# Down weights laid out through DRAM in four transfers, and slot rows interleaved over the partitions

## The edit

The split down weights are stored to two DRAM tensors, in two transfers, and read back from there into the layout of the groups, in two more. On the host the 44 routed blocks of the down weights are put in another order, so that a partition's row in DRAM is cut into experts and inner columns by plain strides; the dense down products find their block by `down_place`. In the groups, the down product of 128 rows takes every second row of a slot (HS = SL // 128 = 2) as its stationary operand, so that a partition of the result holds two neighbouring rows, and a store writes 1024 contiguous bytes where it wrote 512.

```diff
@@ -61,6 +61,7 @@
 N_LAST = N_GROUPS + NGR
 NI = N_LAST + DM * RB - N_SHARED
 XB = 4
+HS = SL // 128
 ZR = NT * SL // (128 * ST)
 ZL = ZR // (NC - 3)
 ZF = ZR - ZL * (NC - 3)
@@ -270,7 +271,7 @@
         s_idx = sem("places_found")
         s_rz, s_zero = sem("zero_rows_made"), sem("slot_rows_cleared")
         s_scat = [sem(f"rows_scattered_{k}") for k in range(8)]
-        s_wd = sem("down_weights_moved")
+        s_wm, s_wd = sem("down_weights_in_memory"), sem("down_weights_moved")
         s_xl = [sem(f"slot_rows_loaded_{k}") for k in range(XB)]
         s_ya, s_yv = sem("slot_rows_by_scalar"), sem("slot_rows_by_vector")
         s_yst = [sem(f"slot_rows_stored_{k}") for k in range(XB)]
@@ -382,6 +383,7 @@
             return slice(0, EI) if grouped(n) else slice(0, 128)
 
         xs = nc.dram_tensor("slot_rows_in", (NT * SL, 2 * D), F16, kind="Internal").ap()
+        wm_hi, wm_lo = (nc.dram_tensor(f"down_weights_{k}", (128, RR * D), F16, kind="Internal").ap() for k in ("high", "low"))
         ys = nc.dram_tensor("slot_rows_out", (NT * SL, D), F32, kind="Internal").ap()
         xs_z = xs.rearrange("(k p i) d -> k p i d", p=128, i=ST)
 
@@ -449,15 +451,14 @@
             pieces(NP // WB - 1)
 
             sp.wait_ge(s_wsplit, NP)
+            for dst, src in ((wm_hi, w_hi), (wm_lo, w_lo)):
+                sp.dma_start(dst, src[:, 2 * WC:2 * WC + RR * D]).then_inc(s_wm, 16)
             sp.wait_ge(s_pv, NC * CB)
             sp.wait_ge(s_xb, NC)
-            for dst, src in ((wd_hi[:, :], w_hi), (wd_lo, w_lo)):
-                to = dst.rearrange("p (q x d) -> p q x d", q=NS, x=SE)
-                down_rows = src[:, 2 * WC:2 * WC + RR * D].rearrange("p (q m d) -> p q m d", q=NS, m=SB)
-                for x_ in range(SE):
-                    for m_ in range(SB):
-                        sp.dma_start(to[m_:m_ + SB * (SR - 1) + 1:SB, :, x_, :],
-                                     down_rows[SR * x_:SR * x_ + SR, :, m_, :]).then_inc(s_wd, 16)
+            sp.wait_ge(s_wm, 32)
+            for dst, src in ((wd_hi[0:EI, :], wm_hi), (wd_lo[0:EI, :], wm_lo)):
+                rows_ = src.rearrange("p (m c) -> (p m) c", m=SB).rearrange("(x h) (q d) -> h q x d", h=EI, d=D)
+                sp.dma_start(dst.rearrange("h (q x d) -> h q x d", q=NS, x=SE), rows_).then_inc(s_wd, 16)
 
             def store_dense(m):
                 sp.wait_ge(s_fin, m + 1)
@@ -472,8 +473,8 @@
                     sp.wait_ge(s_ya, g // 2 + 1)
                 else:
                     sp.wait_ge(s_yv, g // 2 + 1)
-                sp.dma_start(ys[g * CT:(g + 1) * CT, :].rearrange("(s p) d -> p s d", p=128),
-                             y_b[g % XB][:, :, :]).then_inc(s_yst[g % XB], 16)
+                sp.dma_start(ys[g * CT:(g + 1) * CT, :].rearrange("(i p h) d -> p i h d", p=128, h=HS),
+                             y_b[g % XB][:, :, :].rearrange("p (i h) d -> p i h d", h=HS)).then_inc(s_yst[g % XB], 16)
 
             def store_sparse(c):
                 sp.wait_ge(s_xo, CB * (c + 1))
@@ -1693,9 +1694,12 @@
             def dense_item(m, j):
                 return m * RB + j + (N_LAST - N_SHARED if m * RB + j >= N_SHARED else 0)
 
+            def down_place(block):
+                return block if block >= RR else block % SB * NS + block // SB
+
             def down(n, block, start=False, stop=False):
                 wait_low(pe, n)
-                split_product(bank(6), bass.ds(2 * WC + block * 128, 128), h_hi[:, n % 2, :], h_lo[:, n % 2, :],
+                split_product(bank(6), bass.ds(2 * WC + down_place(block) * 128, 128), h_hi[:, n % 2, :], h_lo[:, n % 2, :],
                               start, stop).then_inc(s_d, 1)
 
             def y_transpose(m):
@@ -1728,13 +1732,14 @@
                 g, k = n - N_GROUPS, n % 2
                 wait_low(pe, n)
                 if g == 0:
-                    pe.wait_ge(s_wd, 16 * 2 * SE * SB)
+                    pe.wait_ge(s_wd, 32)
                 if g < 2:
                     pe.wait_ge(s_sx, SC)
                 wait(pe, s_yv if k else s_ya, g // 2)
                 for q in range(CB):
                     out_ = slot_bank(k)[:, q * 128:(q + 1) * 128]
-                    h, l = (st[0:EI, k, q * 128:(q + 1) * 128] for st in (h_hi, h_lo))
+                    first = q // HS * SL + q % HS
+                    h, l = (st[0:EI, k, first:first + HS * 127 + 1:HS] for st in (h_hi, h_lo))
                     cols = bass.ds(firsts[q * 128 // SL], D)
                     t.matmul(out_, h, wd_hi[0:EI, cols], start=True, stop=False)
                     t.matmul(out_, l, wd_hi[0:EI, cols], start=False, stop=False)
@@ -1840,6 +1845,7 @@
     rows_g = np.concatenate([np.asarray(L0_ffn_Wg).reshape(NE * EI, D)[columns], np.asarray(L0_ffn_Sg), pad])
     rows_u = np.concatenate([np.asarray(L0_ffn_Wu).reshape(NE * EI, D)[columns], np.asarray(L0_ffn_Su), pad])
     rows_d = np.concatenate([np.asarray(L0_ffn_Wd).transpose(0, 2, 1).reshape(NE * EI, D)[order], np.asarray(L0_ffn_Sd).T, pad])
+    rows_d[:RR * 128] = rows_d[:RR * 128].reshape(NS, SB, 128, D).transpose(1, 0, 2, 3).reshape(RR * 128, D)
     w_all = np.concatenate([rows_g.T, rows_u.T, rows_d.reshape(RB, 128, D).transpose(1, 0, 2).reshape(128, RB * D)], 1)
```

## What the kernel has to compute

```python
x = x + _L0_xattn_ref(_layernorm(x), ctx, ctx, mask, Wq, bq, Wk, bk, Wv, bv, Wo, bo)   # 16 heads of 8
# _L0_ffn_ref on _layernorm(x), E = 64, I = 88, TOP_K = 8, S_I = 176
def _mlp(x, gw, uw, dw):
    return jax.nn.silu(x @ gw.T) * (x @ uw.T) @ dw.T
rw = _route(x, gate_w, gate_bias)                  # (T, E), eight nonzero weights a row
expert_out = jax.vmap(lambda gw_, uw_, dw_: _mlp(x, gw_, uw_, dw_))(Wg, Wu, Wd)
routed = jnp.einsum('eth,te->th', expert_out, rw)
out = (routed + _mlp(x, Sg, Su, Sd))               # added to x
```

## The kernel as it stood

| | |
|---|---|
| time, median of 3 (lowest, highest) | 1070.3 us (1068.52, 1077.26) |
| the profiled execution: its time, its span | 1076.28 us, 1074.5 us |
| TensorE matmul busy | 845.3 us (79%) |
| VectorE, ScalarE, GpSimd busy | 693.3, 548.1, 598.9 us |
| chain that ended last, by line | SPq L459 22%, DMA xrow<-slot_rows_in 6% |
| HBM read, written | 25.12 MB, 44.04 MB |

### Its profile

One profiled execution on the slowest core, in us unless ns is written; L12 is line 12 of the kernel. 1 busy time (PEld: TensorE's weight loads), 2 busy tenths in 40 slices (PEclk: granted clock), 3 DMA queues, 4 the chain that ended last, 5 costly groups with the idle time before them and its releaser, 6 DMA issues.

```text
span 1074.5 us, 23777 instructions
## 1 busy us (share of the span) xinstructions
PE 845.3 (79%) x8125; PEld 527.8 (49%) x8125; DVE 693.3 (65%) x1400; ACT 548.1 (51%) x1022; POOL 598.9 (56%) x690
## 2 busy tenths in 40 slices
PE   5989889888889878999300077788889999999997
PEld 2565555555545443544200077777765444444453
DVE  2447676677676799977100057663357888888887
ACT  3555455555544554554200045555556666666664
POOL 6154564665647577777300034444448778788762
PEclk9989899899888999999755589999999999999998
DMA  4071643625101122222100179889941111111110
GB/s 139 13 206 50 174 126 98 181 79 149 50 9 42 35 61 59 61 54 59 19 11 11 22 165 194 198 195 200 199 116 37 36 52 37 38 45 45 45 27 20
DMA packets 179747, 90.16 MB, mean 84 GB/s; under 512 B 89216, under 2 KB 174400, under 8 KB 179648
## 3 DMA queue, kind: packets, MB, share of 16 engines
q1 hardware_dynamic: 171456, 72.08, 28.3%
q0 software_dynamic: 8192, 16.79, 5.5%
HBM read 25.12 MB, written 44.04 MB: 64 GB/s over the span
## 4 chain that ended last, share of the span: by engine, by line
PE 41%; SPq 23%; issue 9%; POOL 7%; DVE 7%; DMA 7%; ACT 5%; POOLq 0%; ACTq 0%; DVEq 0%
SPq L459 22%; DMA xrow<-slot_rows_in 6%; PE ps L1479 6%; PE ps L1660 5%; PE ps L1662 5%; PE ps L1661 5%; POOL k_st L664 3%; PE ps L1722 2%; PE ps L1458 2%; PE ps L1432 2%; PE ps L1723 2%; PE ps L1724 2%; PE ps L1465 1%; PE ps L1398 1%; PE ps L1386 1%
## 5 line engine op out<-in xcount | busy, mean ns | idle before, releaser
L889 ACT ACTIVATE v_z<-ps 128x512 f32<-128x512 f32 (+1 forms) x256 | 152.6, 596 | 286.0 <-PE ps L1724 169.0
L664 POOL TENSOR_TENSOR k_st<-w_in,q_st 128x512 f16<-128x512 f32 (+1 forms) x140 | 162.2, 1159 | 243.9 <-ACT q_st L895 216.6
L895 ACT ACTIVATE q_st<-w_in 128x512 f16<-128x512 f32 (+1 forms) x256 | 159.7, 624 | 47.1 <-DVE w_in L1231 42.5
L1216 DVE TENSOR_TENSOR w_in<-v_z,ps 88x512 f32<-88x512 f32 (+1 forms) x80 | 54.7, 684 | 190.2 <-PE ps L1724 172.4
L1722 PE MATMUL ps<-xrow,w_hi 128*88 128x256 f16 x256 | 71.7, 280 | 128.5 <-DMA xrow<-slot_rows_in 110.7
L608 POOL DMA_INDIRECT slot_rows_in<-xrow,idx x128 | 132.4, 1035 | 37.6 <-issue 37.1
L1209 DVE TENSOR_TENSOR v_z<-v_z,ps 128x512 f32<-128x512 f32 x176 | 120.4, 684 | 45.7 <-PE ps L1662 38.7
L1660 PE MATMUL ps<-x2t_hi,w_hi 128*128 128x512 f16 x384 | 146.6, 382 | 0.3 <-DVE w_in L1216 0.3
L1661 PE MATMUL ps<-x2t_lo,w_hi 128*128 128x512 f16 x384 | 146.5, 382 | 0.0
L1662 PE MATMUL ps<-x2t_hi,w_lo 128*128 128x512 f16 x384 | 146.3, 381 | 0.0
L675 POOL DMA_INDIRECT stage<-slot_rows_out,idx x128 | 128.3, 1002 | 31.3 <-issue 27.0
(11 more groups left out here) (204 smaller groups left out, 1785.2 us busy)
## 6 DMA issues: line engine op xcount, KB each, us to landing
slot_rows_in<-zeros SPq DMA_DIRECT2D x16, 1024.0 KB, 8.9
w_in<-w_all_dram SPq DMA_DIRECT2D x48, 184.0 KB, 3.3
slot_rows_out<-x2tf SPq DMA_DIRECT2D x16, 256.0 KB, 3.3
slot_rows_out<-xn SPq DMA_DIRECT2D x16, 256.0 KB, 2.5
slot_rows_out<-o_t SPq DMA_DIRECT2D x16, 256.0 KB, 2.6
slot_rows_out<-v_st SPq DMA_DIRECT2D x16, 256.0 KB, 3.3
stage<-w_hi SPq DMA_DIRECT2D x176, 8.0 KB
p_s<-w_lo SPq DMA_DIRECT2D x176, 8.0 KB
```

The lines of the kernel that those rows point to most:

```text
L664: g.tensor_tensor(h_lo[at[0], at[1], :], h_f[at[0], at[1], :], h_hi[at[0], at[1], :], ALU.subtract).then_inc(s_hl, 1)
L889: a.activation(sg[rows, k, :], bank(k)[rows, :], ACT.Silu).then_inc(s_sg, 1)
L895: a.activation(h_hi[rows, k, :], h_f[rows, k, :], ACT.Copy).then_inc(s_hh, 1)
```

## Expected

The prediction took the sync queue's 352 small transfers ahead of the first group load as the bound, then DMA engines 91% busy in the group stage. Sum: 1070.3 - 97.8 - 10 = 962.5, predicted 963 us, range 948 to 978.

## On the chip

The kernel now needs 9.3% less time.

The changed kernel takes 971.08 us, median of 4 runs (968.28 to 972.58), where the kernel before took 1069.41 us in the same rounds (1062.94 to 1077.26). The ratio is 0.9075, with a 95% interval of 0.9009 to 0.9141. The profiled execution of the changed kernel has a span of 970.7 us.

What follows compares the result with a forecast made beforehand.

Steps and rivals of the forecast that it cites:

- The wait of 97.8 us goes: Start of the group stage: TensorE's longest wait for slot rows, behind 352 small sync-queue transfers, vanishes whole, saving 97.8 us.
- The transfers back from DRAM are short and off the path: Sync queue after attention: 11,264 packets of 25 ns take about 18 us over 16 engines, ending by 420 us.
- The larger stores save 10 us: Group stage, 169 us: 512 store packets a group become 256 of double size; saving between none and a sixth, taken as 6%.
- Every second column as stationary operand costs little: Down products of the groups: left operands read at every second column were expected to cost little; no size given.
- The way to the other side: Transfers back run on one engine, 282 us from 358; first down product waits until 640 us, time about 1,085 us; slower 0.02.

## Review

### Why the prediction was right, and where it was not

**The cause.** The change made the kernel 98 us faster (1069.41 to 971.08 us, ratio 0.9075, interval 0.9009 to 0.9141) because the first load of the group stage no longer stands behind 352 small transfers in the sync queue. In the kernel before, each of those occupied the queue for 0.73 us, 257 us in all, from 358.2 to 615.4 us. The load behind them was issued at 616.1 us, though the last of the scatters that write its rows had been issued at 512.6 us, and TensorE waited 97.75 us for it:

```profile
358.20 128.55 SPq L459 DMA_DIRECT2D stage<-w_hi  x176
486.79 128.56 SPq L459 DMA_DIRECT2D p_s<-w_lo  x176
...
619.86 0.44 PE L1722 MATMUL ps<-xrow,w_hi 128*88 128x256 f16 x1 [97.75 <-DMA xrow<-slot_rows_in]
```

The columns are start us, duration us, instruction, and in brackets the idle time before it and what ended that. In the changed kernel the load is issued at 512.1 us, 3.0 us behind the last scatter; before, it was 103.5 us behind it. With the way through DRAM alone, and the stores left at 512 bytes, the kernel took 970.88 us. With the interleaved rows and the 1024-byte stores alone it took 1068.61 us against 1068.89 (ratio 0.9993, 0.9959 to 1.0027).

The Trainium skill, Perfetto Trace Analysis, What "DMA-bound" means, lists an issuing engine's sequencer full of DMA slices as a limit of its own, apart from the DMA engines. The trace agrees: the sync queue was solid for 257 us while the DMA engines were 22% busy until 516 us and 8% from there to 600 us.

**The wait of 97.8 us goes: right.** The prediction took the longest wait of TensorE for a group load and expected all of it to vanish. The longest that is left is 1.4 us, and for the first load there is none: TensorE goes from its dense work straight to the first group. From the end of attention to the end of the span, the profiled executions differ by 100.3 us, 2.5 more than the wait. Most of these 2.5 us is TensorE's clock, which the prediction left out. Before, behind the long wait, the granted clock was 0.50 (1.2 of 2.4 GHz) from 619 to 623 us, and the first products of the stage started 0.21 us apart where they start 0.11 us apart at full clock. That went on for 3.8 us, so by estimate it cost half of them, 1.9 us. In the changed kernel the clock at the start of the stage is 1.00.

**The transfers back from DRAM are short and off the path: right, and 18 us was a little low.** The forecast spread 11,264 packets of 25 ns over 16 engines. The engines were almost fully busy from about 357 to 382 us:

```profile
DMA  2210222789999999999889999999999843220222
...
q1 hardware_dynamic: 11286, 2.88, 53.9%
```

This is the changed kernel, 350 to 390 us in slices of 1 us, with the packets of the sync queue in it and their share of the 16 engines' time. The transfers' own packets took 0.539 x 40 = 21.6 us of all 16 engines, where 18 were forecast; the scatters of the Pool queue share the engines in that time. They were through 130 us ahead of the first group load.

**The larger stores save 10 us: wrong.** This is the step that failed. The forecast read "DMA engines 91% busy" as a limit of the group stage, and took a saving between none (bytes set a packet's cost) and a sixth (packets do). The first reading doesn't hold: with half of the bytes of each group's store left out, the DMA share fell from 0.94 to 0.79 and the stage only from 166.9 to 163.1 us. And the saving in the engines' own time was nearly none. The mean packet of the stage, loads and stores together, took 24.9 ns with 512-byte stores and 29.3 ns with 1024-byte ones, at the same share (0.93) and 199 and 201 GB/s; with a sixth fewer packets for a group, that is at most 2% less engine time. The Trainium skill, DMA: Bandwidth & Descriptors, Why small descriptors are slow (HBM only), gives about 3 cycles of overhead on a packet beside one for each 32 bytes; the estimate by it is 35 cycles for one of 1024 bytes against 38 for two of 512, a saving of 8% on the stores alone. The trace has at most 2% for loads and stores together, which neither confirms nor refutes the 8%, as the stores' share of the engines' time was not measured alone. In the stage the runs show 1.4 us on average, within their spread, and in the time none: with the larger stores alone the ratio was 0.9993, and its interval leaves at most 4.4 us of gain. So the term was 10 us and measured 0 within that, which is why the time came out at 971 and not at 963 us. The range of 948 to 978 us was wide enough to hold the miss.

**Every second column as stationary operand costs little: right.** The weight load of a down product took 97 to 98 ns before and 98 ns after:

```profile
L1739 PEld LDWEIGHTS ps<-stage,q_st 88*128 88x128 f16 x256 | 24.9, 97 | 4.5 <-issue 4.4
```

```profile
L1744 PEld LDWEIGHTS ps<-stage,q_st 88*128 88x128 f16 x256 | 25.0, 98 | 5.0 <-issue 4.9
```

The first is the line of the kernel before, the second of the changed one; columns are busy us, mean ns, idle before it.

**The way to the other side, that the transfers back run on one DMA engine, 282 us long: did not happen**, as the 25 us above show. What can undo most of the gain is the number of issues, with the route as it is. With the same route through DRAM cut into 352 transfers, the kernel took 1032.67 us in its one run: the transfers held the queue for 222 us, the first load came 65.8 us later behind the last scatter than in the changed kernel, TensorE waited 63.1 us for it, and from the end of attention to the end 65.7 us were lost. Cut into 176 transfers it took 977.66 us, also in one run: the queue was through 40 us ahead of the last scatter, and from the end of attention to the end it took 617.1 us against 616.0.

What holds the group stage at 2.6 us a group is left open. With 28 us of TensorE's work taken out of it (a third of the gate and up products), it fell by 6.4 us; with half of the store bytes taken out, by 3.8 us; with neither taken out it spans 164.9 to 168.1 us from one kernel to the next. That fits two limits of nearly the same length, TensorE's own chain and the transfers, each covering the other's relief; a run that takes away both was not made, so this is argued and not shown. Nor did a run change the order of the sync queue, in which loads stand behind the stores of earlier groups; it may hold the stage as well.

### What to carry to other kernels

Count the issue time of a queue, not only the bytes behind it: a queue that works in order makes everything behind a long row of small transfers late. What that costs is what the consumer waits: a load 65.8 us late made TensorE wait 63.1 us, as it still had 2.7 us of other work. Shortening the queue pays only until the data is ready and the consumer free (here 176 issues were nearly as good as two). A DMA share above 0.9 doesn't show that the DMA engines set the pace: look at what the consumer waits for (TensorE waited 11 us for loads in the whole stage of the changed kernel) before crediting a saving there.

### What the runs showed of the hardware that was not expected

- For small transfers the time of an issue hardly depended on the number of runs: 0.63 us for 32 runs of 256 bytes from DRAM into one partition, 0.65 us for 64 runs. Between two on-chip tiles, with 32 runs into eight partitions, it was 0.73 us. The whole tile's 5,632 runs in one transfer held the queue 1.0 us, and the second such transfer, right behind it, 11.3 us. Sixteen transfers of zeros in a row, 1,024 runs of 512 bytes each, held it 45.3 us, 2.8 us each.
- The same DMA busy share stood for different rates: 0.94 at 199 GB/s in the group stage of the changed kernel, 0.94 at 209 GB/s when TensorE had a third fewer gate and up products there. The share of busy time was not a measure of how near the engines were to their limit.
